# Cross attention with another order of steps on every engine, and self-attention's key columns laid out for three score products

### What is the reference?

```python
x = x + self_attention(layernorm(x))            # 16 heads; three key sets per head
x = x + cross_attention(layernorm(x), ctx, ctx) # 16 heads of 16 channels, 77 context tokens
x = x + ffn(layernorm(x))                       # 4-bit weights, 16-bit quantised activations

# self-attention, per head (q, k have 96 channels, v has 32)
a1 = attn(q, k1, v1, causal=True)    # BASE keys: 256, from a latent
a2 = attn(q, ks, vs, causal=False)   # SEL keys: the 64 tokens with the largest importance
a3 = attn(q, kw, vw, causal=True)    # WIN keys: 256
out = (gate[0] * a1 + gate[1] * a2 + gate[2] * a3) @ w_proj

# cross attention
q, k, v = heads(query @ Wq.T + bq), heads(ctx @ Wk.T + bk), heads(ctx @ Wv.T + bv)
out = softmax(q @ k.T / 4) @ v
out = out @ Wo.T + bo
```

### Which lines change?

Cross attention: every engine goes through the same steps in another order. On TensorE the second score tile of a row comes after the values and keys, both head products stand together, the heads' transposes come before the queries, and the transposes of the second norm (hT) come last, behind the output product. VectorE makes the first `shift` of the next row at the end of a period and not at the start of its own. On ScalarE `exps` is split in two (`exps` and `uppers`), the copy of hT moves to the next period, and the context copy comes later. GpSimd takes the inverse deviations ahead of the lower halves. The rotation of PSUM banks and the order of the DMA issues follow.

Self-attention: the WIN and BASE key columns are laid out in alternating tiles of 128 (WIN 0, BASE 0, WIN 1, BASE 1) behind the query and SEL columns. A head's scores are then three float32 products (512, 64 and 320 columns) and two mask products of 256 columns, in place of four (448, 128, 128 and 192) and four of 128. Reads and writes of WIN or BASE by VectorE, ScalarE and GpSimd become strided over two tiles; the rotations of GpSimd (not shown) write through the same pattern, and one ScalarE copy per row becomes two.

```diff
@@ -51,13 +51,11 @@
 WIN, BASE, SEL = 0, 1, 2
 GATE_ORDER = [2, 0, 1]
 
-QC, WC0, SC0, BC0 = 0, T, 2 * T, 2 * T + KEEP
+QC, SC0, KC0 = 0, T, T + KEEP
 HCOLS = 3 * T + KEEP
 
-S1, S0 = 64, 640
-
-SEG = {(1, WIN): (0, 256), (1, SEL): (256, 64), (1, BASE): (320, 256),
-       (0, WIN): (576, 128), (0, SEL): (704, 64), (0, BASE): (768, 128)}
+
+SEG = {(1, WIN): 0, (1, BASE): P, (1, SEL): 4 * P, (0, SEL): 4 * P + KEEP, (0, WIN): 5 * P, (0, BASE): 6 * P}
 PCOLS = 896
 PROB = {(1, WIN): (0, 256), (1, BASE): (256, 256), (0, WIN): (512, 128), (0, BASE): (640, 128),
         (1, SEL): (768, 64), (0, SEL): (832, 64)}
@@ -386,6 +384,13 @@
 
             return flat[:, (h % 2) * 1024:(h % 2) * 1024 + 1024]
 
+        def by_tile(cols):
+            return cols.rearrange("p (u k) -> p u k", u=TT)
+
+        def keys(cols, a):
+
+            return cols[:, KC0:KC0 + 4 * P].rearrange("p (u a k) -> p u a k", u=TT, a=2)[:, :, a, :]
+
         def cut(upper_lower, *index):
             return [t[index] for t in upper_lower]
 
...
@@ -640,15 +645,12 @@
                 def add(out, left, right, start=False, stop=False):
                     return pe.matmul(out, left, right, start=start, stop=stop, skip_group_check=True)
 
-                add(S[:, 64:512], q1, qk[:, WC0:WC0 + 448], start=True)
-                add(S[:, 192:320], identb[:, :], maskb[:, 0:P], stop=True)
-                add(S[:, 512:640], q1, qk[:, WC0 + 448:HCOLS], start=True)
-                add(S[:, 512:640], identb[:, :], maskb[:, 0:P])
-
-                add(S[:, S0:S0 + P], q0, qk[:, WC0:WC0 + P])
-                add(S[:, S0 + P:S0 + 2 * P + KEEP], q0, qk[:, SC0:SC0 + KEEP + P])
-                add(S[:, S0:S0 + P], identb[:, :], maskb[:, 0:P])
-                add(S[:, S0 + P + KEEP:S0 + 2 * P + KEEP], identb[:, :], maskb[:, 0:P], stop=True)\
+                add(S[:, 0:4 * P], q1, qk[:, KC0:KC0 + 4 * P], start=True)
+                add(S[:, 2 * P:4 * P], identb[:, :], maskb[:, :], stop=True)
+
+                add(S[:, 4 * P:4 * P + KEEP], q1, qk[:, SC0:SC0 + KEEP], start=True)
+                add(S[:, 4 * P + KEEP:7 * P], q0, qk[:, SC0:SC0 + KEEP + 2 * P])
+                add(S[:, 5 * P:7 * P], identb[:, :], maskb[:, :], stop=True)\
                     .then_inc(s_s.sem, 1)
 
             def values(r, par, h):
...
@@ -731,8 +733,8 @@
                 if n == 1:
 
                     s_group[gg].wait_ge(act, r, GDMA * (g // 2))
-                    act.activation(st[:, gg, 0, BC0:BC0 + T], halves[:, 0, :], ACT.Copy, scale=1.0 / WSCALE)
-                    copy(st[:, gg, 0, WC0:WC0 + T], halves[:, 1, :], s_copy, scale=1.0 / WSCALE)
+                    act.activation(keys(st[:, gg, 0, :], BASE), by_tile(halves[:, 0, :]), ACT.Copy, scale=1.0 / WSCALE)
+                    copy(keys(st[:, gg, 0, :], WIN), by_tile(halves[:, 1, :]), s_copy, scale=1.0 / WSCALE)
                 if n == 3:
 
                     s_mul.wait_ge(act, r, nth_product((g, n)) + 1)
...
@@ -803,10 +806,14 @@
 
                 s_pl.wait_ge(act, r, h - 1)
                 for n, (i, a) in enumerate(PIECES):
-                    at, width = SEG[i, a]
-                    to, _ = PROB[i, a]
+                    at = SEG[i, a]
+                    to, width = PROB[i, a]
                     c = 3 * (1 - i) + a
-                    m = act.activation(Pr[:, h % 2, to:to + width], S[:, 64 + at:64 + at + width], ACT.Exp,
+                    out, src = Pr[:, h % 2, to:to + width], S[:, at:at + width]
+                    if i and a != SEL:
+                        out = by_tile(out)
+                        src = S[:, 0:4 * P].rearrange("p (u a k) -> p u a k", u=TT, a=2)[:, :, a, :]
+                    m = act.activation(out, src, ACT.Exp,
                                        bias=nmax[:, h % 2, c:c + 1])
                 m.then_inc(s_exp.sem, 1)
 
...
@@ -1056,15 +1070,12 @@
 
                 s_exp.wait_ge(dve, r, h - 1, 1)
                 m = nmax[:, h % 2, :]
-                both = lambda at, n, apart: S[:, at:at + 2 * apart].rearrange("p (a k) -> p a k", k=apart)[:, :, 0:n]
-
-                dve.tensor_reduce(m[:, 0:2], both(S1, T, T + KEEP), AX.X, ALU.max, negate=True)\
-                    .then_inc(s_max.sem, 1)
-                dve.tensor_reduce(m[:, 3:5], both(S0, P, P + KEEP), AX.X, ALU.max, negate=True)\
-                    .then_inc(s_max.sem, 1)
-                sel = S[:, S1 + T:S0 + P + KEEP].rearrange("p (a k) -> p a k", k=KEEP)
-                dve.tensor_reduce(m[:, 2:6:3], sel[:, 0:8:7, :], AX.X, ALU.max, negate=True)\
-                    .then_inc(s_max.sem, 1)
+                dve.tensor_reduce(m[:, 0:2], S[:, 0:4 * P].rearrange("p (u a k) -> p a u k", u=TT, a=2), AX.XY, ALU.max,
+                                  negate=True).then_inc(s_max.sem, 1)
+                dve.tensor_reduce(m[:, 3:5], S[:, 5 * P:7 * P].rearrange("p (a k) -> p a k", a=2), AX.X, ALU.max,
+                                  negate=True).then_inc(s_max.sem, 1)
+                dve.tensor_reduce(m[:, 2:6:3], S[:, 4 * P:5 * P].rearrange("p (i k) -> p i k", i=TT), AX.X, ALU.max,
+                                  negate=True).then_inc(s_max.sem, 1)
 
             def head_pair(r, pair):
 
...
@@ -1249,7 +1260,7 @@
             for c in range(-2, B + 2):
                 period(c, real(c + 2), real(c), real(c - 1), real(c - 2))
 
-        ORDER = [("V", 0), ("K", 2), ("PV0", -1), ("hT", -2), ("xT", 2), ("PV1", -1), ("q", 2), ("OT", -1), ("y", -1)]
+        ORDER = [("V", 0), ("K", 2), ("PV0", -1), ("PV1", -1), ("xT", 2), ("OT", -1), ("q", 2), ("y", -1), ("hT", -2)]
         in_bank = [(name, c + off) for c in range(-2, B + 2) for name, off in ORDER if 0 <= c + off < B]
         BANK = {use: 4 + k % NBANKS for k, use in enumerate(in_bank)}
         BEFORE = dict(zip(in_bank[NBANKS:], in_bank))
...
@@ -1342,14 +1355,16 @@
                     load_x1(n + 1)
                 if cur is not None:
                     transpose(cur, 0)
-                if q is not None:
-                    s_xT[1].wait_ge(sp, q, 1)
-                    sp.dma_start(h_dram[bass.ds(q, 1)].rearrange("o p c -> p (o c)"),
-                                 hT[q % 2][:, :, :].rearrange("p a b -> p (a b)")).then_inc(s_out[q % 2].sem, 16)
+                if n is not None and n + 1 < B:
+
+                    s_k_ps.wait_ge(sp, n, 1)
+                    s_ctxl.wait_ge(sp, n, 1)
+                    load_context(n + 1)
                 if c in (0, 1):
                     transpose_weights(c)
                 if c == B + 1:
                     transpose_weights(2)
+                    store_h(B - 1)
 
             periods(sp, period)
             for k in range(2):
...
@@ -1488,27 +1503,26 @@
 
             def period(c, n, cur, p, q):
                 if cur is not None:
-                    scores(cur, 1)
                     values(cur)
                 if n is not None:
                     keys(n)
+                if cur is not None:
+                    scores(cur, 1)
                 if p is not None:
                     heads(p, 0)
-                if q is not None:
-                    transposes(q, 1)
+                    heads(p, 1)
                 if n is not None:
                     transposes(n, 0)
                 if p is not None:
-                    heads(p, 1)
+                    heads_transposes(p)
                 if 0 <= c + 1 < B:
-                    scores(c + 1, 0) if c >= 0 else None
+                    scores(c + 1, 0)
                 if n is not None:
                     queries(n)
-                if c == -1:
-                    scores(0, 0)
                 if p is not None:
-                    heads_transposes(p)
                     output(p)
+                if q is not None:
+                    transposes(q, 1)
 
             periods(pe, period)
 
...
@@ -1620,32 +1637,36 @@
                 copy(wh[n][:, :], wn[n][:, :]).then_inc(s_wup.sem, 1)
 
             def period(c, n, cur, p, q):
-                if n is not None:
-                    context_upper(n)
                 if cur is not None:
                     exps(cur, 0)
+                    uppers(cur, 0)
+                if 0 <= c - 3:
+                    transposed_rows(c - 3, 1)
+                if cur is not None:
+                    value_uppers(cur)
                 if n is not None:
                     key(n)
-                if cur is not None:
-                    value_uppers(cur)
                 if q is not None:
                     norm(q, 1)
                 if n is not None:
                     norm(n, 0)
-                if q is not None:
-                    transposed_rows(q, 1)
+                    context_upper(n)
+                if cur is not None:
+                    exps(cur, 1)
                 if n is not None:
                     transposed_rows(n, 0)
                 if cur is not None:
-                    exps(cur, 1)
+                    uppers(cur, 1)
+                if p is not None:
```

(47 more changed lines are left out.)

### What did one profiled run look like?

The page is one execution under the profiler, slowest core; times in us unless marked ns, Lnnn a source line. Parts: engine busy times, 40 slices in busy tenths (PEclk is TensorE's granted clock), DMA queues, the critical chain, the costliest instruction groups (busy, mean ns, idle before and its releaser), DMA issues. The chain is left out here.

```text
span 1939.6 us, 50082 instructions
## 1 busy us (share of the span) xinstructions
PE 1603.9 (83%) x18478; PEld 1303.8 (67%) x18478; DVE 1397.0 (72%) x3320; ACT 1302.0 (67%) x3234; POOL 947.8 (49%) x711
## 2 busy tenths in 40 slices
PE   3899999999999999999999998468788739960039
PEld 2678778778778778778778776357667628850038
DVE  4777777777777777777777775367777745659876
ACT  3677877877877877877877876256666625569443
POOL 0466666666666666656666665245555410014530
PEclk7999999999999999999999998669888869985569
DMA  4598899988989988988998989445565533330434
GB/s 171 118 192 183 180 188 184 185 181 187 180 189 183 185 185 182 187 185 182 181 188 183 186 176 192 139 79 121 123 136 105 124 86 114 130 125 0 148 125 128
DMA packets 636633, 301.41 MB, mean 155 GB/s; under 512 B 579968, under 2 KB 593280, under 8 KB 636032
## 3 DMA queue, kind: packets, MB, share of 16 engines
q1 hardware_dynamic: 636416, 298.51, 69.7%
HBM read 46.49 MB, written 29.36 MB: 39 GB/s over the span
## 5 line engine op out<-in xcount | busy, mean ns | idle before, releaser
L876 POOL TENSOR_TENSOR PH<-Pr,PH 128x896 f16<-128x896 f32 x256 | 483.2, 1888 | 117.1 <-ACT PH L711 117.1
L809 ACT ACTIVATE Pr<-ps,nmax 128x256 f32<-128x256 f32 (+2 forms) x1536 | 451.8, 403 | 117.0 <-DVE nmax L1066 116.5
L641 PE MATMUL ps<-QK 96*128 96x128 f32 (+2 forms) x2048 | 500.5, 372 | 3.5 <-ACT Pr L809 2.3
L856 POOL TENSOR_TENSOR st<-rot 128x512 f32<-128x512 f32 (+1 forms) x208 | 211.6, 1018 | 371.0 <-DVE rot L986 371.0
L641 PEld LDWEIGHTS ps<-QK 96*128 96x128 f32 x2048 | 292.1, 193 | 84.1 <-issue 72.0
L711 ACT ACTIVATE PH<-Pr 128x896 f16<-128x896 f32 x256 | 243.3, 950 | 26.4 <-DMA PT<-PH 11.2
L1061 DVE TENSOR_REDUCE nmax<-ps 128x2 f32<-128x512 f32 x256 | 175.2, 684 | 66.8 <-PE ps L641 66.4
L641 PE MATMUL ps<-maskb,identb 128*128 128x128 bf16 x1024 | 184.8, 221 | 0.0
L672 PE MATMUL ps<-V_upper,PT 128*128 128x33 f16 x2048 | 168.7, 178 | 15.8 <-DMA PT<-PH 15.6
L672 PEld LDWEIGHTS ps<-V_upper,PT 128*128 128x128 f16 x2048 | 162.2, 97 | 24.1 <-issue 19.3
L2084 PE MATMUL ps<-wdT_upper,oq_upper 128*128 128x256 f16 x192 | 53.0, 276 | 143.2 <-DVE oq_lower L2278 143.2
(11 more groups left out here) (299 smaller groups left out, 4759.1 us busy)
## 6 DMA issues: line engine op xcount, KB each, us to landing
QK<-st SPq DMA_DIRECT2D x768, 104.0 KB, 2.2
u_scratch<-ubuf SPq DMA_DIRECT2D x16, 768.0 KB, 3.5
ubuf<-u_scratch SPq DMA_DIRECT2D x16, 768.0 KB, 4.3
PT<-PH SPq DMA_TRANSPOSE x288, 4.1
xin<-in_x SPq DMA_DIRECT2D x16, 256.0 KB, 3.2
x_residual<-in_x SPq DMA_DIRECT2D x16, 256.0 KB, 3.4
x_scratch<-x_residual SPq DMA_DIRECT2D x16, 256.0 KB, 2.8
x<-x_scratch SPq DMA_DIRECT2D x16, 256.0 KB, 3.2
```

The source lines that it names most:

```text
L641: return pe.matmul(out, left, right, start=start, stop=stop, skip_group_check=True)
L809: m = act.activation(Pr[:, h % 2, to:to + width], S[:, 64 + at:64 + at + width], ACT.Exp, bias=nmax[:, h % 2, c:c + 1])
L856: pool.tensor_tensor(out, rot1[:, k % 2, :, 0:width], rot2[:, k % 2, :, 0:width], ALU.add)\
L876: pool.tensor_tensor(both[:, 1, :], Pr[:, h % 2, :], both[:, 0, :], ALU.subtract)\
```

### How fast was the old version?

| | value |
|---|---|
| median of 3 runs | 1944.7 us (1940.42 to 1945.72) |
| the profiled execution, its own time | 1941.41 us |
| its span in the profile | 1939.6 us |
| busy share of the span: PE, PEld, DVE, ACT, POOL | 83%, 67%, 72%, 67%, 49% |
| self-attention, 650 to 1050 us: PE busy, granted clock | 391.88 of 400 us, 1.00 |
| same stretch: DVE, ACT, POOL busy | 312.33, 309.41, 247.05 us |
| cross attention, 1420 to 1500 us: PE busy, granted clock | 65.08 of 80 us, 0.87 |
| same stretch: DVE, ACT, POOL busy | 56.88, 51.86, 42.88 us |

### What was predicted before the run?

The prediction took self-attention as bound by TensorE and cross attention by no engine alone, with TensorE waiting 3.7 us per period. Cross attention's -30 us and self-attention's -8 us sum to -38 us: about 1907 us, range 1880 to 1940.

### What happened to the run time?

Change in run time: -2.9%.

The changed kernel takes 1888.06 us (median of 4 runs, 1884.91 to 1891.31) against 1945.21 us before (4 runs, one more than in the table ahead, 1940.42 to 1947.07): ratio 0.971, 95% interval [0.969, 0.973], 57 us less. The profiled execution took 1886.46 us, its span is 1884.7 us.

What follows compares the result with a forecast made beforehand.

Steps and rivals of the forecast that it cites:

- cross attention term: Cross attention: 1.9 us of TensorE's 3.7 us of waits per period saved, times 16 rows, -30 us.
- TensorE recovers 1.9 of 3.7 us of waits per period: Cross attention: of TensorE's waits for normed rows (2.6 us) and heads' rows (1.1 us), 1.9 us per period goes, -30 us.
- VectorE's stall of 1.6 us goes, and with it the wait for the norm: Cross attention: inverse deviations ahead of GpSimd's lower halves remove a VectorE stall of about 1.6 us amid the norm chain.
- The second norm's transposes at the end of the period free the chain: Cross attention: residual, statistics, norm and transposes get a whole period instead of a few microseconds; no separate size given.
- The heads' transposes now wait for the normalised heads: Cross attention: a new TensorE wait, expected to cost about half of what is won.
- The strongest way to the other side: New heads wait eats the 3.7 us and one more per period, 64-column product cancels self-attention's gain: about 1961 us; slower 0.09.
- Self-attention gets 8 us less, since fewer products are narrow: Self-attention scores: one narrow product instead of three, at 0.03 us for each of 256 heads, -8 us.

### Why was the prediction right, and what it left out?

The prediction gave 1907 us, faster, and a range of 1880 to 1940; the kernel takes 1888. The direction and the range held. The size of the cross attention term did not (30 us forecast, 46 in the traces), and neither did several of the reasons given.

**The main cause.** The time comes from cross attention, whose period fell from 18.04 to 15.12 us (eleven periods: 198.46 to 166.37 us). Two things make it up. First, the new order takes shorter at the same clock: periods at full granted clock take 14.55 us, and those of nearly the old order (only the two head products put together) take 16.47, 1.9 us more, of which 1.6 are idle time of TensorE (3.4 against 1.8 us). Second, TensorE keeps its clock more of the time: its mean was 0.88 of full speed before and 0.96 after, a mix of its two levels of 1.2 and 2.4 GHz. That this alone is worth much was shown by a kernel that put ten useless products per period into TensorE's waits of the old order: more work, nothing moved, and it took 1921.1 us in place of 1944.7, with periods of 16.68 us at a clock of 0.99. So of the 2.9 us, about 2 are the order and 0.9 are the clock. This split is an estimate: the old order never ran a whole period at full clock, and its length there is put at 16.6 us, between the 16.47 and the 16.68; then the clock cost 18.04 - 16.6 = 1.4 us a period before and 15.12 - 14.55 = 0.6 after.

Within the order, the steps need each other. The kernel with the self-attention layout alone took 1937.1 us. With all of the change except that GpSimd kept its first lower halves ahead of the inverse deviations it took 1918.3 us, with periods of 17.56 us, hardly shorter than the old 18.04. With that step too it is 1888.1 us and 15.12 us. So about 30 us hang on this one step of GpSimd, but only once the other engines go in the new order: in the old order the same step alone lost 6 us. Which of the other steps carries the first 19 us, 3 of which lie in the feed-forward part that no step touches, was not isolated.

The Trainium skill, "TensorE: Matmul & The Clock Gate", section "HAM oscillation — how this bites in real kernels", tells of waits between bursts of products that bring the clock down again in every turn of a loop. The trace of the kernel before agrees: each of twelve periods in a row had a mean granted clock of 0.82 to 0.91, with 3.5 us of waits in 18, and filling those waits with useless products gave 0.99. The waits alone do not decide it, though: with the two head products put together, five of twelve periods kept the full clock with 3.4 us of waits in each.

**"TensorE recovers 1.9 of 3.7 us of waits per period": right, but only part of the term.** Its waits for the normed rows and for the heads went from 3.7 to 1.7 us per period, and its idle time in all from 3.51 to 1.77 us. The prediction counted nothing for its busy time; that fell too, from 14.53 to 13.35 us for the same work, 1.2 us more per period. The term was put at 30 us, 1.9 us for each of 16 rows; the traces show 46 us less for cross attention. The twelve full periods gave 36 of them, 3.0 us each. The start, before the first residual, gave 9.3 (78.91 to 69.60 us, clock 0.65 to 0.71), which the sum did not count, and the last four rows, where the pipeline drains, gave 0.6 where the sum counted 7.6. Its period of 18.3 us, from twelve waits in 220 us, is 18.04 us by the spacing of the residuals.

**"VectorE's stall of 1.6 us goes, and with it the wait for the norm": the stall went, the path was wrong for the old order.** With the inverse deviations ahead of GpSimd's lower halves, and nothing else changed, the old kernel lost the stall (VectorE busy 11.41 in place of 13.03 us per period) and took 6 us more, 1951.1 against 1944.7. VectorE's next wait, for the values' upper halves from ScalarE, grew from 1.3 to 2.9 us, and TensorE still waited 1.96 us for the norm: ScalarE came to it only after the keys' copy and the values' upper halves, 1.3 us behind TensorE's keys. In the new order the same move counts: without it the changed kernel took 1918.3 us, 30 more. There VectorE waits only 1.16 us before the values' lower halves, and the stalls take 2.3 us a period, so those halves came 1.2 us later behind the residual (5.57 in place of 4.41 us), and the clock fell again to 0.87. So the forecast that this stall is worth something was right, but for the new order alone. Why the old kernel even lost 6 us was not isolated.

The Trainium skill, "SBUF — State Buffer", section "SBUF: two separate sides", describes a port pair of VectorE and GpSimd that is an exclusive lock: a GpSimd operation, or a VectorE operation in a two-port mode or with two inputs in SBUF, whichever starts first, holds it for the whole instruction. The stall looks like that: a VectorE operation on two columns, 0.16 us elsewhere, took 2.59 us beside a GpSimd operation of 2.65 us and ended with it. That the lock is its cause is our reading; the traces do not show in which mode VectorE ran.

**"The second norm's transposes at the end of the period free the chain": not a gain.** With these transposes put back ahead of the first norm's, behind both head products, the kernel took 1880.4 us, 7.6 less than the 1888.1 of the change, with a period of 14.19 us. Nor does TensorE wait there: 0.9 us in all, in 160 us, for the rows of both norms.

**"The heads' transposes now wait for the normalised heads": right.** They wait 12.5 us in eleven periods, 1.1 us each, while the waits for the normed rows fell from 2.6 to 0.6 us and the 1.1 us before the output product are gone: a cost of about a third of what was won, where half was forecast. The strongest way to the other side, in which this wait eats all the rest, did not come.

**"Self-attention gets 8 us less, since fewer products are narrow": right in size, the reason not borne out.** With that part alone the kernel took 1937.1 us against 1944.7, 7.6 us less. TensorE is the limit there, busy for 389.9 of 400 us in the trace (not the 391.88 us given ahead of the result). But the float32 products of one head take 1.63 us before and 1.62 after, for the same 896 columns: the narrow ones lose about as much in the new layout, where 64 and 320 columns run at 1.98 ns each against 1.68 for the wide one. With the mask products a head's scores take 1.87 us before and 1.85 after, which is 5 us for 256 heads; the rest of the gain lies outside the scores and was not found. That the sum came out within 1 us is in part luck.

The last 3.5 us of difference between the two spans lie in the unchanged feed-forward part, which took 348.0 to 352.4 us in eight traces whatever the kernel; they cannot be put down to the change.

### What carries over to other kernels?

Where TensorE is the busiest engine of a loop and still waits in every turn, count its waits twice: once as idle time and once as a lower clock for the work around them. One run with useless products put into the waits shows whether the clock alone is worth anything; here it was worth 23.5 us. A stall that a trace shows on an engine may be taken up by a later wait of that engine, as here in the old order, where removing it lost 6 us; in another order of steps the same move saved 30 us. Several moves that depend on each other are best undone one at a time from the finished order, since one of them may cost time: here one did, 7.6 us.

### What did the runs show of the hardware that was not expected?

Ten float32 products of 128x128 per period, with no use at all, made the kernel 23.5 us faster (ratio 0.9886), and the granted clock in their stretch went from 0.88 to 0.99. A period of the changed kernel at 0.89 took 16.19 us where one at full clock took 14.55, while with the second norm's transposes put back one at 0.88 took 14.30 against 14.18: nearly the same mean clock cost 1.6 us in one order and 0.1 in the other. In the kernel with the useless products a period at 0.90 took 16.68 us and one at full clock 16.67. Where in the period the clock fell was not looked into, so why the cost differs stays open. The first two rows are from the kernel with the transposes put back, the last two from the one with the useless products:

```profile
1417.10:1431.28 14.18, 12.79 (x184) 11.19 (x183) 11.43 (x27) 12.01 (x27) 9.37 (x8) 1.00 0.69 155
1374.45:1388.75 14.30, 13.70 (x184) 12.17 (x183) 11.52 (x27) 12.01 (x27) 9.36 (x8) 0.88 0.77 155
1434.52:1451.20 16.68, 16.56 (x206) 14.92 (x207) 13.11 (x28) 12.08 (x27) 9.41 (x8) 0.90 0.61 133
1451.20:1467.87 16.67, 15.32 (x206) 13.48 (x207) 13.11 (x28) 11.98 (x27) 9.42 (x8) 1.00 0.63 133
```
